# Additive attention: queries of a tile in another order, masked keys left out in the diagonal units

## The chip, the cores and the metric

The program runs on one NeuronCore of a Trainium2 chip (trn2). The metric is the device time of one execution, in microseconds; lower is better. Five engines work side by side, each through its own queue in order: TensorE (PE), VectorE (DVE), ScalarE (ACT), GpSimd (POOL) and SyncE (SP), which here only issues DMAs. They wait for each other through semaphores.

## What is computed

A model of four layers runs in one launch: a selective scan in four directions, a gated EMA block, linear attention and a spectral filter, and in the last layer additive attention and a mixture of eight experts. The change lies in the additive attention alone. Cut to it, the reference is:

```python
B, S, H, A = 8, 1024, 128, 16          # here B = 2 images, S = 4096 tokens
f = jnp.einsum('bih,ha->bia', x, W1[:h])
g = jnp.einsum('bjh,ha->bja', x, W1[h:])
t = jnp.tanh(f[:, :, None, :] + g[:, None, :, :] + b1)
scores = jnp.einsum('bija,a->bij', t, w2[:, 0]) + b2[0]
flag = jnp.tril(jnp.ones((n_seq, n_seq)), -1)      # only keys before the query
e = jnp.exp(scores) * flag
w = e / (jnp.sum(e, axis=-1, keepdims=True) + 1e-10)
return jnp.einsum('bij,bjh->bih', w, x)
```

For each pair of a query i and an earlier key j there are 16 tanh values. With 2 x 4096 x 4095 / 2 pairs the tanh is most of the work of this stage.

## The kernel before

**Layout.** The 8192 tokens form 64 tiles of 128 queries (P = 128). A partition of `g_rep` and `f_bias` is one of 8 query rows (R = 8) times one of 16 features (A = 16). So one addition of `g_rep` (keys along the free dimension) and one column of `f_bias` gives the tanh argument of 8 queries with many keys, and a tile of 128 queries takes 16 such additions. They are arranged as QG = 4 groups `g` of 4 slices `j`. Slice j of group g holds the queries 32 j + 8 g + (0 to 7) of the tile.

**A unit.** A unit is one tile of queries against up to SEG = 8 blocks of 128 keys. For each of its four groups:
- VectorE, `add` (L1941 to L1952): four `tensor_scalar` additions into a buffer `th`, of which there are three (TH = 3, in the trace two parts of `u_tok` and `th_own`). It waits until TensorE has read what stood in that buffer.
- ScalarE, `run` (L1878): one tanh in place over the four slices.
- TensorE, `run` (L1920): for each half of up to 512 keys and each slice j a matmul with the weights `w2[:, g, :]` (128 x 32), which sums over the 16 features and puts the scores of 8 queries into partitions 32 j + 8 g of `ps_s`. The four groups accumulate into the same 32 partitions; the other columns of `w2[:, g, :]` are zero.

Then ScalarE takes exp of the scores (L1869), TensorE turns them with transposes into `ps_e` (L1896), VectorE copies them out (`take`, L1962) and multiplies the block on the diagonal by the mask `later` (L1965), TensorE weighs the tokens with them (L1905), and VectorE collects the result in `a_acc` (L1974, L1977).

**Order.** Everything is unrolled, and each engine's order is written out by hand. exp of unit k - 1 stands behind tanh of group 1 of unit k; the transposes of k - 1 behind the scoring of group 1, its weighing behind the scoring of group 2. On VectorE the take of unit k - 2 stands behind the add of group 0, its collect behind the add of group 1. One step:

```python
for g in range(QG):
    add(this, k, g)
    if g == 0 and (k > 1 or before):
        take(this, before, k - 2)
    if g == 1 and (k > 1 or before):
        collect(this, before, k - 2)
```

First come the 64 diagonal units, in eight runs of eight: unit m of a run (m = 1 to 8) has m blocks of keys, of which the last one holds the diagonal. Then come 96 units below the diagonal, all with eight blocks.

**The last block** (L2004 to L2031) divides by the sums, turns `wn` back to channels by partitions, and adds to `xt`. It is a loop of eight iterations with two chunks of four 128x128 tiles each: VectorE writes two `wn`, TensorE makes eight transposes, VectorE adds two results. The layer norm of the expert block follows.

Of the kernel before, what the change touches and what calls it, by code (L numbers as in the profile page):

```python
# [9 lines left out]
ALU = mybir.AluOpType  # L10
AX_X = mybir.AxisListType.X

P = 128
# [4 lines left out]
CH = 512  # L18
# [1702 lines left out]
def additive_attention(nc, xt, cm, we, u):  # L1721
# [5 lines left out]
    QB = P // R  # L1727
# [3 lines left out]
    QG = 4  # L1731
    with ExitStack() as ctx:
# [81 lines left out]
        with ExitStack() as inner:  # L1814
# [20 lines left out]
            def runs(run, finish):  # L1835
# [11 lines left out]
                            before, x0 = this, x0 + SEG  # L1847
                finish(before)

            def unit(this, before, k):  # L1850


                x0, tile0, key0, diagonal = this if k >= 0 else before
                kk = k % SEG
                return x0 + kk, tile0 + kk, key0, kk + 1 if diagonal else SEG, diagonal

            with nc.Block() as block:
                @block.scalar
                def _(act):
                    act.preload_act_table(ACT.Tanh)  # L1860
                    act.sem_inc(e_turned, FREE)

                    def exp(this, before, k):
                        x, _, _, m, _ = unit(this, before, k)

                        act.wait_ge(scored, x * QG + (QG + TH))

                        act.wait_ge(e_turned, x + 1)
                        act.activation(e[k % 2][:, 0:m * P], ps_s[k % 2][:, 0:m * P], ACT.Exp,  # L1869
                                       bias=we("b2", 0)).then_inc(e_ready, 1)  # L1870

                    def run(this, before):
                        for k in range(SEG):
                            x, _, _, m, _ = unit(this, before, k)
                            for g in range(QG):
                                some = th[(x * QG + g) % TH][:, :, 0:m * P]
                                act.wait_ge(z_ready, x * QG + (g + 1))
                                act.activation(some, some, ACT.Tanh).then_inc(tanh_ready, 1)  # L1878
                                if g == 1 and (k > 0 or before):
                                    exp(this, before, k - 1)  # L1880

                    runs(run, lambda last: exp(None, last, -1))

                @block.tensor
                def _(pe):
# [23 lines left out]

                    def run(this, before):  # L1910
                        for k in range(SEG):
                            x, _, _, m, _ = unit(this, before, k)

                            pe.wait_ge(e_ready, x + 1)
                            for g in range(QG):
                                pe.wait_ge(tanh_ready, x * QG + (g + 1))
                                for h in range(0, m * P, CH):
                                    c = min(CH, m * P - h)
                                    for j in range(QG):
                                        mm = pe.matmul(ps_s[k % 2][32 * j:32 * (j + 1), h:h + c], w2[:, g, :],  # L1920
                                                       th[(x * QG + g) % TH][:, j, h:h + c],
                                                       start=(g == 0), stop=(g == QG - 1))
                                mm.then_inc(scored, 1)
                                if g == 1 and (k > 0 or before):
                                    turn(this, before, k - 1)
                                if g == 2 and (k > 0 or before):
                                    weigh(this, before, k - 1)
# [8 lines left out]
                def _(dve):  # L1936
# [4 lines left out]

                    def add(this, k, g):

                        x, tile, key0, m, _ = unit(this, None, k)
                        i = x * QG + g

                        dve.wait_ge(scored, i + 1)
                        for j in range(QG):

                            ins = dve.tensor_scalar(th[i % TH][:, j, 0:m * P], g_flat[:, bass.ds(key0 * P, m * P)],  # L1950
                                                    f_flat[:, bass.ds(tile * QB + (QG * j + g), 1)], None, ALU.add)
                        ins.then_inc(z_ready, 1)  # L1952

                    def take(this, before, k):

                        x, _, _, m, diagonal = unit(this, before, k)
                        dve.wait_ge(e_turned, x + (1 + FREE))

                        dve.wait_ge(o_mul, x + 1)
                        whole = m - 1 if diagonal else m  # L1960
                        if whole > 0:
                            ins = dve.tensor_copy(et[k % 2][:, 0:whole, :], ps_e[:, 0:whole, :])  # L1962
                        if diagonal:

                            ins = dve.tensor_tensor(et[k % 2][:, whole, :], ps_e[:, whole, :], cm("later"), ALU.mult)  # L1965
                        ins.then_inc(et_ready, 1)

                    def collect(this, before, k):
# [26 lines left out]
        with ExitStack() as inner:  # L1995
# [8 lines left out]
            with nc.Block() as block:  # L2004
# [18 lines left out]
                def _(pe):  # L2023
                    with pe.Fori(0, NC // 2) as i:
                        for s in range(2):
# [1 line left out]

                            pe.wait_ge(wn_ready, t + 1)
                            for j in range(CH // P):
                                mm = pe.transpose(ps_x[s][:, j * P:(j + 1) * P], wn[s][:, j, :], cm("ident"))  # L2030
                            mm.then_inc(x_mul, 1)  # L2031


# [419 lines left out]
```

## Time and profile before

| | |
|---|---|
| median of 3 runs | 8610.46 us (8610.40 to 8627.96) |
| the profiled execution | 8619.73 us, its span 8617.8 us |
| mean granted TensorE clock in it | 0.932 of 2.4 GHz |
| TensorE busy | 7143.3 us (83%) |
| VectorE busy | 6866.0 us (80%) |
| ScalarE busy | 5208.8 us (60%) |
| GpSimd busy | 3444.0 us (40%) |

The shares are means over stages with different limits. The additive attention is the part from 6177 us to 8261 us; GpSimd and the DMA queues have nothing to do in it. A time in a row of the timeline is the start of an instruction in us from the start of the span; the duration of one instruction can overlap the next one on its engine, so the distance of two starts is what it takes of the engine's time.

### The profile page before, as it was taken

How to read it: one execution, taken by the hardware profiler on the slowest of the kernel's cores; microseconds unless marked ns; L12 is line 12 of the kernel's file. 1: busy time of each engine (PE TensorE's matmuls, PEld its weight loads, DVE VectorE, ACT ScalarE, POOL GpSimd, SP SyncE). 2: the span in 40 equal slices, each digit the busy share in tenths (PEclk: the TensorE clock that was granted, in tenths of full speed). 3: DMA queues.
4: the chain of work that ended last, by engine and by line, in shares of the span. 5: the costliest groups of instructions: out<-in, count | busy, mean ns of one | idle time of the engine just before them, and what ended most of it. 6: DMA issues, size and time to landing. Idle time of an engine off the chain costs nothing. (4 is left out here: it accounts for less than half of the span.)

```text
span 8617.8 us, 98199 instructions
## 1 busy us (share of the span) xinstructions
PE 7143.3 (83%) x27680; PEld 3578.7 (42%) x27680; DVE 6866.0 (80%) x8721; ACT 5208.8 (60%) x6486; POOL 3444.0 (40%) x1486
## 2 busy tenths in 40 slices
PE   6899988987999999996659999999776677777767
PEld 2333333333333333332428999998333232232243
DVE  6999999986999999995565665565588888888857
ACT  2555555553555555553334555554599999999931
POOL 2999999990999999991000000000000000000000
PEclk9999999998899999998879999999899999999979
DMA  1323333320333233330012333332000000000000
GB/s 68 106 103 106 103 106 109 106 89 18 109 107 105 103 109 108 104 105 5 0 55 49 53 53 51 53 53 60 23 1 1 1 1 1 1 1 1 1 3 17
DMA packets 223747, 483.97 MB, mean 56 GB/s; under 512 B 21784, under 2 KB 95768, under 8 KB 221600
## 3 DMA queue, kind: packets, MB, share of 16 engines
q1 hardware_dynamic: 223424, 480.13, 18.9%
q8 instruction: 146, 2.39, 0.1%
q14 instruction: 177, 1.45, 0.1%
HBM read 461.17 MB, written 18.87 MB: 56 GB/s over the span
## 5 line engine op out<-in xcount | busy, mean ns | idle before, releaser
L578 DVE TENSOR_TENSOR_SCAN h_b<-ps_da_b,state_b,dbx_b 128x512 f32<-128x512 f32 x2048 | 2481.4, 1265 | 20.7 <-PE ps_y_b L406 18.1
L614 POOL TENSOR_TENSOR h_b<-h_b,c_all_b 128x1024 f32<-128x1024 f32 x1024 | 2395.5, 2358 | 112.8 <-ACT state_b L476 111.9
L489 ACT ACTIVATE ps_da_b<-delta_b,neg_a_b 128x512 f32<-128x512 f32 x2048 | 1403.5, 690 | 1521.6 <-DVE h_b L578 1509.9
L406 PE MATMUL ps_y_b<-h_b,common_sb 128*128 128x512 f32 x4096 | 2120.4, 656 | 141.4 <-ACT y_b L481 131.6
L406 PEld LDWEIGHTS ps_y_b<-h_b,common_sb 128*128 128x128 f32 x4096 | 794.3, 206 | 1461.6 <-issue 1242.1
L1878 ACT ACTIVATE u_tok<-u_tok 128x4096 f32<-128x4096 f32 (+5 forms) x427 | 1300.9, 3118 | 15.1 <-DVE u_tok L1950 14.4
L1950 DVE TENSOR_SCALAR u_tok<-g_rep,f_bias 128x1024 f32<-128x1024 f32 (+7 forms) x1708 | 1009.6, 656 | 222.3 <-PE ps_s L1920 220.0
L1667 DVE TENSOR_TENSOR v_lo<-s_ps_v,v_hi 128x512 fp32r<-128x512 f32 x1024 | 693.0, 692 | 571.4 <-ACT v_hi L1638 568.7
L1920 PE MATMUL ps_s<-u_tok,w 128*32 128x512 f32 (+3 forms) x6152 | 698.7, 568 | 384.7 <-ACT u_tok L1878 384.1
L1638 ACT ACTIVATE v_hi<-s_ps_v 128x512 fp32r<-128x512 f32 x1024 | 613.7, 600 | 658.9 <-PE s_ps_v L1574 601.1
L602 POOL TENSOR_TENSOR dbx_b<-u_b,b_all_b 128x1024 f32<-128x1024 f32 x384 | 904.9, 2357 | 0.2
L552 DVE TENSOR_TENSOR dbx_b<-u_b,ps_b_b 128x1024 f32<-128x1024 f32 x640 | 769.2, 1202 | 86.2 <-PE ps_b_b L394 69.8
L1878 ACT ACTIVATE th_own<-th_own 128x4096 f32<-128x4096 f32 (+7 forms) x213 | 663.6, 3116 | 7.4 <-DVE th_own L1950 7.0
L1950 DVE TENSOR_SCALAR th_own<-g_rep,f_bias 128x1024 f32<-128x1024 f32 (+5 forms) x852 | 504.0, 655 | 108.4 <-PE ps_s L1920 107.9
L1920 PE MATMUL ps_s<-th_own,w 128*32 128x512 f32 (+3 forms) x3064 | 348.9, 568 | 189.4 <-ACT th_own L1878 188.9
L1920 PEld LDWEIGHTS ps_s<-u_tok,w 128*32 128x32 f32 x6152 | 165.7, 109 | 784.1 <-issue 403.1
L394 PE MATMUL ps_b_b<-bc_rows_b,common_sb 16*128 16x512 f32 x640 | 378.0, 671 | 52.8 <-DVE dbx_b L552 52.8
L394 PE MATMUL ps_b_b<-bc_rest_b,common_sb 16*128 16x512 f32 x640 | 382.4, 680 | 39.6 <-DVE dbx_b L552 39.2
L1573 PE MATMUL s_ps_o<-v_lo,phi_hi 128*128 128x512 f32 x1024 | 410.6, 401 | 0.0
L1572 PE MATMUL s_ps_o<-v_hi,phi_hi 128*128 128x512 f32 x1024 | 409.8, 400 | 0.0
L1572 PE MATMUL s_ps_v<-m_hi,x_hi 128*128 128x512 f32 x1024 | 405.9, 396 | 3.5 <-DVE x_lo L1654 3.5
L1574 PE MATMUL s_ps_o<-v_hi,phi_lo 128*128 128x512 f32 x1024 | 407.3, 398 | 0.0
(330 smaller groups left out, 9081.7 us busy)
## 6 DMA issues: line engine op xcount, KB each, us to landing
c_all_b<-bc_rows SPq DMA_DIRECT2D x512, 512.0 KB, 3.6
b_all_b<-bc_rows SPq DMA_DIRECT2D x384, 256.0 KB, 3.4
phi_in<-phi_table SPq DMA_DIRECT2D x256, 256.0 KB, 4.8
spectrum<-x_spec SPq DMA_DIRECT2D x32, 256.0 KB, 4.6
spec_in<-spectrum SPq DMA_DIRECT2D x64, 128.0 KB, 2.7
xt<-in_x_cm_dram SPq DMA_DIRECT2D x4, 1024.0 KB, 7.9
x_spec<-in_m_plus_dram SPq DMA_DIRECT2D x4, 1024.0 KB, 7.2
x_spec<-in_m_minus_dram SPq DMA_DIRECT2D x4, 1024.0 KB, 10.2
```

What stands on the lines that cost most here:

```text
L394: pe.matmul(ps_b[i % 2][:, :], bass.AP(tensor=pick.tensor, offset=pick.offset, ap=[list(pick.ap[0]), [0, P]]), rows[s][0:NS, :], start=Tru ...
L406: pe.matmul(ps_y[:, half, :], cm("ident"), h[H_AT[n]][:, half, :], start=(n == 0), stop=(n == NS - 1)).then_inc(y_summed, 1)
L489: act.activation(da[half][:, :], delta[s][:, half, :], ACT.Exp, scale=neg_a[:, k, half, n:n + 1]).then_inc(da_ready, 1)
L552: dve.tensor_tensor(dbx[n % NR][:, :, :], u[s][:, :, :], halves(ps_b[i % 2][:, :], 2), ALU.mult).then_inc(dbx_ready, 1)
L578: dve.tensor_tensor_scan(h[r][:, half, order], da[half][:, order], dbx[n % NR][:, half, order], state[:, k % 2, half, n:n + 1], ALU.mult, ...
L602: pool.tensor_tensor(dbx[n % NR][:, :, :], u[s][:, :, :], halves(b_all[j // NB][:, j % NB, :], 2), ALU.mult).then_inc(pool_dbx_ready, 1)
L614: pool.tensor_tensor(h[H_AT[n]][:, :, :], h[H_AT[n]][:, :, :], halves(c_all[n // NQ % NR][:, n % NQ, :], 2), ALU.mult).then_inc(hc_ready, 2)
L1572: pe.matmul(out, hi_a.bitcast(R32), hi_b.bitcast(R32), start=start, stop=False)
L1667: dve.tensor_tensor(v_lo[n % 2][:, :, j, :].bitcast(R32), ps_v[j][:, :].rearrange("p (k e) -> p k e", k=4), v_hi[n % 2][:, :, j, :], ALU.s ...
L1878: act.activation(some, some, ACT.Tanh).then_inc(tanh_ready, 1)
L1920: mm = pe.matmul(ps_s[k % 2][32 * j:32 * (j + 1), h:h + c], w2[:, g, :], th[(x * QG + g) % TH][:, j, h:h + c], start=(g == 0), stop=(g == ...
L1950: ins = dve.tensor_scalar(th[i % TH][:, j, 0:m * P], g_flat[:, bass.ds(key0 * P, m * P)], f_flat[:, bass.ds(tile * QB + (QG * j + g), 1)], ...
```

## The change

Queries change their places. Group g now holds the queries of group 3 - g, and slice and group swap roles: slice j of group g holds the queries 32 (3 - g) + 8 j + (0 to 7). So group 0 holds the last 32 queries of a tile, group 3 the first 32. In a diagonal unit the queries of group g never look at the last 32 g keys, and `reach` leaves these out: the add, the tanh and the scoring matmuls of group g cover m x 128 - 32 g keys. In `ps_s` partition 32 j + 8 n + r (n = 3 - g) now holds query 32 n + 8 j + r of the tile, where before it held query 32 j + 8 n + r. The mask is read in that order, and the last block puts the rows back: in place of each transpose stands an fp32 matmul with the identity read with its columns reordered.

```diff
@@ -1847,6 +1847,14 @@
                             before, x0 = this, x0 + SEG
                 finish(before)

+            def reach(m, diagonal, g):
+
+                return m * P - (g * 32 if diagonal else 0)
+
+            def by_row(ap):
+
+                return ap.rearrange("p (j g r) -> p j g r", j=QG, g=QG)
+
             def unit(this, before, k):


@@ -1871,9 +1879,9 @@

                     def run(this, before):
                         for k in range(SEG):
-                            x, _, _, m, _ = unit(this, before, k)
+                            x, _, _, m, diagonal = unit(this, before, k)
                             for g in range(QG):
-                                some = th[(x * QG + g) % TH][:, :, 0:m * P]
+                                some = th[(x * QG + g) % TH][:, :, 0:reach(m, diagonal, g)]
                                 act.wait_ge(z_ready, x * QG + (g + 1))
                                 act.activation(some, some, ACT.Tanh).then_inc(tanh_ready, 1)
                                 if g == 1 and (k > 0 or before):
@@ -1909,15 +1917,16 @@

                     def run(this, before):
                         for k in range(SEG):
-                            x, _, _, m, _ = unit(this, before, k)
+                            x, _, _, m, diagonal = unit(this, before, k)

                             pe.wait_ge(e_ready, x + 1)
                             for g in range(QG):
                                 pe.wait_ge(tanh_ready, x * QG + (g + 1))
-                                for h in range(0, m * P, CH):
-                                    c = min(CH, m * P - h)
+                                keys = reach(m, diagonal, g)
+                                for h in range(0, keys, CH):
+                                    c = min(CH, keys - h)
                                     for j in range(QG):
-                                        mm = pe.matmul(ps_s[k % 2][32 * j:32 * (j + 1), h:h + c], w2[:, g, :],
+                                        mm = pe.matmul(ps_s[k % 2][32 * j:32 * (j + 1), h:h + c], w2[:, QG - 1 - g, :],
                                                        th[(x * QG + g) % TH][:, j, h:h + c],
                                                        start=(g == 0), stop=(g == QG - 1))
                                 mm.then_inc(scored, 1)
@@ -1941,14 +1950,15 @@

                     def add(this, k, g):

-                        x, tile, key0, m, _ = unit(this, None, k)
+                        x, tile, key0, m, diagonal = unit(this, None, k)
                         i = x * QG + g
+                        keys = reach(m, diagonal, g)

                         dve.wait_ge(scored, i + 1)
                         for j in range(QG):

-                            ins = dve.tensor_scalar(th[i % TH][:, j, 0:m * P], g_flat[:, bass.ds(key0 * P, m * P)],
-                                                    f_flat[:, bass.ds(tile * QB + (QG * j + g), 1)], None, ALU.add)
+                            ins = dve.tensor_scalar(th[i % TH][:, j, 0:keys], g_flat[:, bass.ds(key0 * P, keys)],
+                                                    f_flat[:, bass.ds(tile * QB + (QG * (QG - 1 - g) + j), 1)], None, ALU.add)
                         ins.then_inc(z_ready, 1)

                     def take(this, before, k):
@@ -1962,7 +1972,8 @@
                             ins = dve.tensor_copy(et[k % 2][:, 0:whole, :], ps_e[:, 0:whole, :])
                         if diagonal:

-                            ins = dve.tensor_tensor(et[k % 2][:, whole, :], ps_e[:, whole, :], cm("later"), ALU.mult)
+                            ins = dve.tensor_tensor(by_row(et[k % 2][:, whole, :]), by_row(ps_e[:, whole, :]),
+                                                    cm("later").rearrange("p (g j r) -> p j g r", j=QG, g=QG), ALU.mult)
                         ins.then_inc(et_ready, 1)

                     def collect(this, before, k):
@@ -2027,7 +2038,9 @@

                             pe.wait_ge(wn_ready, t + 1)
                             for j in range(CH // P):
-                                mm = pe.transpose(ps_x[s][:, j * P:(j + 1) * P], wn[s][:, j, :], cm("ident"))
+                                mm = pe.matmul(ps_x[s][:, j * P:(j + 1) * P], wn[s][:, j, :],
+                                               cm("ident").rearrange("p (j g r) -> p g j r", j=QG, g=QG),
+                                               start=True, stop=True)
                             mm.then_inc(x_mul, 1)

```

On ScalarE, where the attention starts: the table load and the units of one and two blocks (`u_tok` and `th_own` are the three `th` buffers, `ae` is the exp). Before:

```order
-L1860 ACT_TABLE_LOAD
-L1878 ACTIVATE u_tok<-u_tok 128x4x128 x2
-L1878 ACTIVATE th_own<-th_own 128x4x128
-L1878 ACTIVATE u_tok<-u_tok 128x4x128
-L1878 ACTIVATE u_tok<-u_tok 128x4x256
-L1878 ACTIVATE th_own<-th_own 128x4x256
-L1869 ACTIVATE ae<-ps_s,we_sb 128x128
-L1878 ACTIVATE u_tok<-u_tok 128x4x256 x2
```

And now:

```order
+L1868 ACT_TABLE_LOAD
+L1886 ACTIVATE u_tok<-u_tok 128x4x128
+L1886 ACTIVATE u_tok<-u_tok 128x4x96
+L1886 ACTIVATE th_own<-th_own 128x4x64
+L1886 ACTIVATE u_tok<-u_tok 128x4x32
+L1886 ACTIVATE u_tok<-u_tok 128x4x256
+L1886 ACTIVATE th_own<-th_own 128x4x224
+L1877 ACTIVATE ae<-ps_s,we_sb 128x128
+L1886 ACTIVATE u_tok<-u_tok 128x4x192
+L1886 ACTIVATE u_tok<-u_tok 128x4x160
```

The number of instructions and their order are the same; the second to fourth tanh of a unit are shorter by 32, 64 and 96 keys in each of four slices.

On VectorE, the units of three and four blocks (`et` is the turned exp, `a_acc` the collected sum). Before:

```order
-L1950 TENSOR_SCALAR th_own<-g_rep,f_bias 128x384 x4
-L1965 TENSOR_TENSOR et<-ps_e,common_sb 128x128
-L1950 TENSOR_SCALAR u_tok<-g_rep,f_bias 128x384 x4
-L1974 COPY a_acc<-aps_o 128x129
-L1950 TENSOR_SCALAR u_tok<-g_rep,f_bias 128x384 x4
-L1950 TENSOR_SCALAR th_own<-g_rep,f_bias 128x384 x4
-L1950 TENSOR_SCALAR u_tok<-g_rep,f_bias 128x512 x4
-L1962 COPY et<-ps_e 128x128
```

And now:

```order
+L1960 TENSOR_SCALAR th_own<-g_rep,f_bias 128x384 x4
+L1975 TENSOR_TENSOR et<-ps_e,common_sb 128x128
+L1960 TENSOR_SCALAR u_tok<-g_rep,f_bias 128x352 x4
+L1985 COPY a_acc<-aps_o 128x129
+L1960 TENSOR_SCALAR u_tok<-g_rep,f_bias 128x320 x4
+L1960 TENSOR_SCALAR th_own<-g_rep,f_bias 128x288 x4
+L1960 TENSOR_SCALAR u_tok<-g_rep,f_bias 128x512 x4
+L1972 COPY et<-ps_e 128x128
```

Again only widths differ, and the multiplication by the mask stands where it stood. In the last block TensorE's rows keep their place too; the transpose of `wn` and the matmul that takes its place are both listed as a matmul of 128x128, once for each tile.

## Rows read from the trace of the kernel before

**Rows 1.** Busy time of each engine in the diagonal units and in those below.

```profile
core 0: us, PE busy (x) PEld busy (x) DVE busy (x) ACT busy (x) POOL busy (x), PEclk, DMA share, GB/s
6177.00:6780.00 603.00, 421.02 (x3912) 179.30 (x3912) 518.71 (x1215) 568.33 (x321) 0.00 (x0) 0.97 0.00 1
6780.00:8222.00 1442.00, 1020.43 (x8448) 428.86 (x8448) 1174.46 (x1720) 1440.02 (x480) 0.00 (x0) 1.00 0.00 1
```

**Rows 2.** ScalarE's timeline: start us, us, instruction, [idle before and releaser].

```profile
6384.91 3.63 ACT L1878 ACTIVATE th_own<-th_own 128x4096 f32<-128x4096 f32 x1
6388.42 3.63 ACT L1878 ACTIVATE u_tok<-u_tok 128x4096 f32<-128x4096 f32 x1
...
6475.09 0.63 ACT L1878 ACTIVATE th_own<-th_own 128x512 f32<-128x512 f32 x1
6475.60 0.63 ACT L1878 ACTIVATE u_tok<-u_tok 128x512 f32<-128x512 f32 x1
6477.34 1.11 ACT L1869 ACTIVATE ae<-ps_s,we_sb 128x1024 f32<-128x1024 f32 x1 [1.11 <-PE ps_s L1920]
...
6482.33 1.06 ACT L1878 ACTIVATE u_tok<-u_tok 128x1024 f32<-128x1024 f32 x1 [1.19 <-DVE u_tok L1950]
...
6484.96 1.06 ACT L1878 ACTIVATE th_own<-th_own 128x1024 f32<-128x1024 f32 x1 [0.81 <-DVE th_own L1950]
...
6493.67 1.92 ACT L1878 ACTIVATE th_own<-th_own 128x2048 f32<-128x2048 f32 x1 [0.22 <-DVE th_own L1950]
```

**Rows 3.** VectorE's timeline of the fifth run of eight units.

```profile
6478.13 0.87 DVE L1950 TENSOR_SCALAR th_own<-g_rep,f_bias 128x128 f32<-128x128 f32 x4
6478.92 1.13 DVE L1950 TENSOR_SCALAR u_tok<-g_rep,f_bias 128x256 f32<-128x256 f32 x4
6479.97 1.08 DVE L1962 COPY et<-ps_e 128x896 f32<-128x896 f32 x1
...
6483.40 0.29 DVE L1974 COPY a_acc<-aps_o 128x129 f32<-128x129 f32 x1 [1.10 <-PE aps_o L1905]
...
6530.40 2.74 DVE L1950 TENSOR_SCALAR u_tok<-g_rep,f_bias 128x1024 f32<-128x1024 f32 x4 [0.52 <-PE ps_s L1920]
6533.06 0.82 DVE L1962 COPY et<-ps_e 128x640 f32<-128x640 f32 x1
```

**Rows 4.** TensorE's timeline where unit 8 ends.

```profile
6471.74 1.93 PE L1920 MATMUL ps_s<-u_tok,w 128*32 128x512 f32 x16 [1.56 <-ACT u_tok L1878]
6473.59 1.83 PE L1905 MATMUL aps_o<-xtok,et 128*128 128x129 f32 x14
6475.35 1.92 PE L1920 MATMUL ps_s<-u_tok,w 128*32 128x512 f32 x16
...
6478.51 1.09 PE L1896 MATMUL ps_e<-common_sb,ae 128*128 128x128 f32 x8 [0.80 <-ACT ae L1869]
```

**Rows 5.** Groups of instructions in the diagonal part: busy us, mean ns, idle before.

```profile
L1965 DVE TENSOR_TENSOR et<-ps_e,common_sb 128x128 f32<-128x128 f32 x63 | 17.7, 282 | 0.0
```

**Rows 6.** TensorE's and VectorE's timelines, last units and last block.

```profile
8203.39 2.05 PE L1905 MATMUL aps_o<-xtok,et 128*128 128x129 f32 x16
...
8225.97 3.69 PE L1905 MATMUL aps_o<-xtok,et 128*128 128x129 f32 x16 [1.32 <-DVE et L1962]
...
8235.14 0.69 DVE L2020 TENSOR_TENSOR xt<-xt,aps_x 128x512 f32 x1 [0.16 <-PE aps_x L2030]
8235.75 1.28 DVE L2014 TENSOR_TENSOR wn<-a_acc,rden 128x512 f32 x2
...
8236.49 1.97 PE L2030 MATMUL aps_x<-common_sb,wn 128*128 128x128 f32 x8 [1.49 <-DVE wn L2014]
```

**Rows 7.** Busy time and granted clock in two short stretches.

```profile
8230.00:8232.00 2.00, 0.00 (x0) 0.00 (x0) 0.77 (x2) 0.00 (x0) 0.00 (x0) 1.00 0.00 0
8234.00:8236.00 2.00, 0.99 (x5) 0.59 (x3) 1.55 (x3) 0.00 (x0) 0.00 (x0) 0.50 0.00 0
```

**Rows 8.** TensorE's timeline in the layer norm behind the attention.

```profile
8261.14 6.61 PE L929 MATMUL n3f_psm<-xt,common_sb 128*128 x8 [1.94 <-PEq L73]
...
8271.02 3.60 PE L929 MATMUL n3f_psm<-xt,common_sb 128*128 x8
```

## The prediction

> **What bounds the kernel now.** I read the busy time by stretches first, because the change touches one stage of a long program. The stage of additive attention runs from 6177 to 8231 us, and its diagonal units fill 6177 to 6780 [rows 1]. There ScalarE is busy 568.3 of 603 us, VectorE 518.7, TensorE 421.0. In the units below the diagonal (6780 to 8222) ScalarE is busy 1440 of 1442 us; the change leaves these alone. So the reader is to see a ScalarE that is the bound, and in the diagonal part about 34.7 us in which it is not.
>
> Where those idle microseconds lie comes from the timeline of ScalarE [rows 2]. One run of eight diagonal units (m = 1 to 8 key blocks) repeats eight times, every 75.3 us. ScalarE waits seven times in each, four of which are shown: 1.11 us before the exp of the eighth unit, 1.19 and 0.81 us in the two-block unit, 0.22 us ahead of the four-block unit; the other three are 0.42, 0.39 and 0.26. From there to the end of the eighth unit it never waits. Units 4 to 8 are therefore paced by ScalarE, the stretch from the end of unit 8 to the end of unit 3 by something else.
>
> What that is, VectorE's and TensorE's timelines say [rows 3, 4]. TensorE scores group 2 of unit 8 at 6471.74, weighs at 6473.59, and only then scores group 3, at 6475.35 to 6477.27; the exp waits for that. Then come exp, the eight transposes (6478.51), VectorE's copy (6479.97), the weighing, and VectorE's collect at 6483.40, behind which its next adds stand in order. From 6483.40 until the four-block unit VectorE works almost without a pause: it sets the pace there.
>
> **What the change removes.** In each of 64 diagonal units, groups 1, 2 and 3 lose 32, 64 and 96 keys of each of four slices: 4 x 192 = 768 elements per partition, on ScalarE's tanh and VectorE's add alike, and 192 columns per slice on TensorE. No instruction disappears; each only gets shorter.
>
> ScalarE's price of an element: tanh of 4096 starts 3.51 us before its successor (6384.91 to 6388.42), tanh of 512 starts 0.51 us before its own (the two of 6475) [rows 2]; that is 3.00 us over 3584 elements, 0.837 ns. So a unit saves 0.643 us of ScalarE. VectorE's: four adds of 1024 take 2.66 us from start to start (6530.40 to 6533.06), four of 128 take 0.79 (6478.13 to 6478.92) [rows 3], which is 0.521 ns an element, 0.40 us a unit. TensorE's: 1024 columns from 6471.74 to 6473.59, 1.8 ns a column [rows 4].
>
> Now one run of eight units, by who sets the pace:
> - Units 4 to 7, ScalarE: 4 x 0.643 = 2.57 us. Does VectorE take over? In unit 4 it needs 16 adds of 0.398 us and 0.6 us for take and collect, 6.97, and 6.57 afterwards; ScalarE needs 4 x 1.80 and an exp of about 0.5, 7.7, and 7.0 afterwards. It does not, and it is further off in larger units.
> - Unit 8 up to its third tanh: (32 + 64) x 4 x 0.837 ns = 0.32 us. The saving on the fourth tanh (0.32) is lost, because TensorE's third scoring and the weighing stand ahead of the fourth scoring. TensorE gives 64 and 96 fewer columns instead, 0.29 us.
> - The copy at 6479.97 stands behind adds which shrink by (64 + 96) x 4 x 0.521 ns = 0.33 us, but cannot start before the transposes end at 6479.60. Between 0 and 0.33; I take 0.20.
> - From 6483.40 on, VectorE: groups 2 and 3 of unit 2 and 1 to 3 of unit 3 lose 352 x 4 elements, 0.73 us.
>
> Sum 4.11 us, times 8 is 33 us. The first run has no unit 8 ahead of it and the last one is followed by full units; each moves this by less than half a microsecond. The bounds: all of it at ScalarE's price, 41.1 us; all at VectorE's, 25.6 us.
>
> One rule of the Trainium skill bears on the adds. By "VectorE: DVE Perf Modes", section "Mode 2×_2P", an fp32 tensor_scalar in SBUF gets two results a cycle if its outermost dimension can be halved. The new widths are all even, so by that rule the slope of 0.521 ns holds. Were it lost, the third rival below would be the outcome.
>
> **What it adds.** The mask multiplication (64 times, 0.282 us [rows 5]) reads its mask in runs of eight elements. No row shows this; between nothing and double. Only units 1 to 3 have VectorE on the path, so double would cost 24 x 0.28 = 6.7 us. I take nothing, since the number of elements is the same.
>
> The last block replaces 64 transposes by 64 real fp32 matmuls with a reordered identity. TensorE is on the path here. In an iteration it takes 1.97 us for eight transposes, VectorE adds the second half after them (8235.14), multiplies the next pair (8235.75), and TensorE starts again at 8236.49 [rows 6]. So every microsecond more in a burst lengthens each of eight iterations. The nearest rows for eight matmuls with 128x128 weights are the weighings of 129 columns: 2.05 us at 2.4 GHz (8203.39) and 3.69 us for the last one (8225.97) at mostly 1.2 GHz [rows 6]. Against 1.97 this is +0.08 or +1.72 us an iteration: +0.6 or +13.8 us in all. Which one depends on the clock. In 8234 to 8236, where TensorE does only transposes, the granted clock is 0.50 (1.2 GHz); in 8230 to 8232, just after the burst of 3.69 us of ordinary matmuls, it is 1.00 (2.4 GHz) [rows 7]. I read from this that the first burst runs at 1.2 GHz and the others at 2.4: 1.72 + 7 x 0.08 = 2.3 us. Then the layer norm that follows begins at the full clock as well: its first eight matmuls took 6.61 us, later ones 3.60 [rows 8], a gain between 0 and 3.0 us, of which I take 2.3. Net nothing.
>
> The Trainium skill, "TensorE: Matmul & The Clock Gate", section "Part 4: PE-mode transpose", says that the full clock does not engage for transposes. The trace agrees as far as it goes (0.50 throughout that block). By the rule real matmuls give 2.3 us, without it 13.8.
>
> The reading of the identity in runs of eight elements is again not in the trace; between nothing and double the burst at full clock, 8 x 2.05 = 16.4 us. I take nothing, as the runs are read along one row of SBUF.
>
> **The sum.** The profiled execution took 8619.73 us (span 8617.8), 9.3 us above the median of 8610.46 and inside the runs shown (to 8627.96). I put the difference on the median: 8610.5 - 33 + 0 = 8578 us, rounded. The granularity of these measurements is about 0.2%, 17 us.
>
> **The rivals.**
> - The clock stays at 1.2 GHz in the last block (or the identity's order costs as much): 8610.5 - 33 + 13.8 = 8591 us. For it: the block's gaps of 1.49 us between bursts [rows 6]. Against it: the clock of 1.00 after one such burst. 22%.
> - VectorE or TensorE paces all diagonal units after the change, and only VectorE's saving counts, with the low clock in the block: -25.6 + 13.8, 8599 us. For it: VectorE is busy 86% of the diagonal part. Against it: the balance in unit 4. 9%.
> - Slower: adds whose width is no multiple of 128 lose their speed and go at the price of a two-source operation, 0.69 us for 512 elements (8235.14) against 0.282 for 128 [rows 5, 6], 1.07 ns an element. Groups 1 to 3 hold 393,216 elements over the 64 units; 0.55 ns more each is 215 us. VectorE's 518.7 - 25.6 + 215 is 708 us, more than the 603 of the stretch, so the kernel would come to about 8715 us. It breaks even once VectorE gains 603 - 493 = 110 us of work. All existing widths are multiples of 128, so the rows can't exclude it. 3%.
> - Every saving at ScalarE's price and the layer norm's clock on top: -41 - 1, 8569 us. 6%.
> - The masked work is not on the path at all and nothing moves: 8610 us, against which stands a ScalarE without gaps from unit 4 on. 2%.
> - My forecast, 8578 (its own range 8570 to 8586): 58%.
>
> **How the numbers follow.** The range goes from 8566 (beyond the fourth rival's sum) to 8600 (first and second rival). Faster by over 0.2%, which is below 8593: forecast 58, fourth rival 6, and 17 of the first rival's 22, 81%. Within 0.2%: 5 + 9 + 2 = 16%. Slower: 3%.
>
> **What would show it.** Diagonal runs every 71.2 us instead of 75.3; tanh of 4x32 near 0.3 us, 4x992 near 3.5; adds of 32 columns near 0.15 us from start to start; ScalarE still without a wait from unit 4 to unit 8; ScalarE's wait before the exp of unit 8 longer, about 1.2 to 1.4 us. In the last block 128 records instead of 64, a period of 3.5 us at clock 1.00, or 5.2 us at 0.50. I am wrong if ScalarE begins to wait for VectorE in units 4 to 8, if adds of odd widths keep a price above 0.52 ns, or if the last block falls between the two periods in a way that neither clock explains.

## The result and the profile after

| | before | after |
|---|---|---|
| median | 8610.46 us | 8579.47 us (8575.67 to 8592.96, 5 runs) |
| ratio | | 0.9961, 95% interval 0.9948 to 0.9975 |
| the profiled execution | 8619.73 us, span 8617.8 | 8592.96 us, span 8591.1 |

The median fell by 31 us (0.36%; the interval of the ratio says 0.25 to 0.52%); 8578 us was forecast. The profiled execution of after is the slowest of its five, so I compare stretch by stretch. Busy time first, the page's line with the busy us, share and instructions of each engine.

```profile
PE 7127.5 (83%) x27744; PEld 3585.2 (42%) x27744; DVE 6837.8 (80%) x8721; ACT 5165.3 (60%) x6486; POOL 3441.9 (40%) x1486
```

Over the whole program ScalarE worked 43.5 us less and VectorE 28.2 us less. TensorE has 64 records more, since a transpose is one record and an fp32 matmul two. The diagonal units, which answer to the first row of [rows 1]:

```profile
core 0: us, PE busy (x) PEld busy (x) DVE busy (x) ACT busy (x) POOL busy (x), PEclk, DMA share, GB/s
6173.00:6746.00 573.00, 404.88 (x3916) 181.86 (x3920) 491.40 (x1216) 528.25 (x322) 0.00 (x0) 0.96 0.00 1
```

They take 573 us for 603, and ScalarE has 44.8 us without work in them where it had 34.7: its work shrank by 40.1 us, the stretch by 30. Its timeline around the end of the first run of eight units shows the prices and the waits [rows 2]:

```profile
6230.88 3.50 ACT L1886 ACTIVATE th_own<-th_own 128x3968 f32<-128x3968 f32 x1
6234.27 1.00 ACT L1877 ACTIVATE ae<-ps_s,we_sb 128x896 f32<-128x896 f32 x1
...
6241.65 0.63 ACT L1886 ACTIVATE th_own<-th_own 128x512 f32<-128x512 f32 x1
6242.16 0.52 ACT L1886 ACTIVATE u_tok<-u_tok 128x384 f32<-128x384 f32 x1
6243.96 1.11 ACT L1877 ACTIVATE ae<-ps_s,we_sb 128x1024 f32<-128x1024 f32 x1 [1.27 <-PE ps_s L1929]
...
6246.37 1.06 ACT L1886 ACTIVATE u_tok<-u_tok 128x1024 f32<-128x1024 f32 x1 [0.73 <-DVE u_tok L1960]
6248.56 0.95 ACT L1886 ACTIVATE u_tok<-u_tok 128x896 f32<-128x896 f32 x1 [1.14 <-DVE u_tok L1960]
...
6258.67 1.91 ACT L1886 ACTIVATE th_own<-th_own 128x2048 f32<-128x2048 f32 x1
```

A tanh of 3968 elements takes 3.39 us of its time (6230.88 to 6234.27) against 3.51 for 4096; by the price of 0.837 ns an element it is 3.40. VectorE in the same place [rows 3]:

```profile
6243.96 0.74 DVE L1960 TENSOR_SCALAR u_tok<-g_rep,f_bias 128x64 f32<-128x64 f32 x4 [1.43 <-PE ps_s L1929]
6244.62 0.67 DVE L1960 TENSOR_SCALAR th_own<-g_rep,f_bias 128x32 f32<-128x32 f32 x4
6245.20 1.13 DVE L1960 TENSOR_SCALAR u_tok<-g_rep,f_bias 128x256 f32<-128x256 f32 x4
...
6249.69 0.29 DVE L1985 COPY a_acc<-aps_o 128x129 f32<-128x129 f32 x1 [1.16 <-PE aps_o L1913]
6249.93 1.01 DVE L1960 TENSOR_SCALAR th_own<-g_rep,f_bias 128x192 f32<-128x192 f32 x4
...
6256.96 1.67 DVE L1960 TENSOR_SCALAR th_own<-g_rep,f_bias 128x512 f32<-128x512 f32 x4
```

Four adds of 64 columns take 0.66 us, four of 32 take 0.58; by 0.521 ns an element from 0.79 for 128 it is 0.66 and 0.59. The adds whose width is no multiple of 128 keep their speed.

The starts of the exp of an eighth unit cut the diagonal part into runs; the first is counted from ScalarE's table load. Seven of them took 74.95, 75.25, 75.25, 75.24, 75.25, 75.26 and 76.43 us before, and 70.96, 70.41, 72.41, 70.90, 72.40, 70.90 and 72.39 now; the eighth, which ends in full units, 79.60 and 75.61. What makes three of the new ones 1.5 to 2 us longer shows in TensorE's timeline of the first and the second turn from unit 8 to unit 1 [rows 4]:

```profile
6247.60 2.05 PE L1913 MATMUL aps_o<-xtok,et 128*128 128x129 f32 x16 [1.13 <-DVE et L1975]
...
6318.02 3.58 PE L1913 MATMUL aps_o<-xtok,et 128*128 128x129 f32 x16 [1.13 <-DVE et L1975]
```

The same weighing takes 2.05 us at 2.4 GHz and 3.58 at mostly 1.2 GHz, and VectorE's collect and all behind it waits. Before, this happened once in seven turns (76.43), now three times.

The granted clock is behind the smaller differences too. In the five runs of 75.25 us TensorE is at half clock for part of units 2 and 3, as in the first of these lines, of before. Now it is so in every run behind the one of 70.41; the second line is the next one without a slow weighing, of 70.90 us:

```profile
6263.60:6266.00 2.40, 2.35 (x16) 0.20 (x8) 2.35 (x7) 2.40 (x3) 0.00 (x0) 0.50 0.00 0
6386.78:6457.68 70.90, 50.13 (x504) 22.49 (x496) 60.80 (x151) 65.57 (x40) 0.00 (x0) 0.98 0.00 1
```

The last block [rows 6, 7] and the layer norm behind it [rows 8]:

```profile
8191.02 2.05 PE L1913 MATMUL aps_o<-xtok,et 128*128 128x129 f32 x16 [1.32 <-DVE et L1972]
8196.43 3.79 PE L2041 MATMUL aps_x<-common_sb,wn 128*128 128x128 f32 x16 [3.36 <-DVE wn L2025]
8201.71 3.78 PE L2041 MATMUL aps_x<-common_sb,wn 128*128 128x128 f32 x16 [1.49 <-DVE wn L2025]
8206.98 2.05 PE L2041 MATMUL aps_x<-common_sb,wn 128*128 128x128 f32 x16 [1.49 <-DVE wn L2025]
...
8228.68 5.39 PE L929 MATMUL n3f_psm<-xt,common_sb 128*128 x8 [1.94 <-PEq L73]
```

```profile
8196.00:8200.00 4.00, 3.57 (x16) 3.49 (x16) 1.66 (x3) 0.00 (x0) 0.00 (x0) 0.50 0.00 0
8207.00:8211.00 4.00, 2.51 (x20) 2.32 (x21) 3.04 (x5) 0.00 (x0) 0.00 (x0) 1.00 0.00 0
```

In the last block two bursts run at 1.2 GHz, then six of 2.05 us at 2.4 GHz, with the period of 3.54 us.

### The profile page after: what moved, and what is told of

Read it like the earlier page. It is cut to its first block and busy times, and to the rows that moved or that the text cites. A ratio compares the mean times of both kernels' runs of the same rounds, so it can differ in the third digit from the quotient of the medians.

```text
span 8591.1 us, 98327 instructions
## 1 busy us (share of the span) xinstructions
PE 7127.5 (83%) x27744; PEld 3585.2 (42%) x27744; DVE 6837.8 (80%) x8721; ACT 5165.3 (60%) x6486; POOL 3441.9 (40%) x1486
## 5 line engine op out<-in xcount | busy, mean ns | idle before, releaser
L614 POOL TENSOR_TENSOR h_b<-h_b,c_all_b 128x1024 f32<-128x1024 f32 x1024 | 2392.8, 2355 | 112.2 <-ACT state_b L476 111.7
L1886 ACT ACTIVATE u_tok<-u_tok 128x4096 f32<-128x4096 f32 (+13 forms) x427 | 1267.7, 3033 | 19.4 <-DVE u_tok L1960 19.1
L1960 DVE TENSOR_SCALAR u_tok<-g_rep,f_bias 128x1024 f32<-128x1024 f32 (+17 forms) x1708 | 992.2, 646 | 217.5 <-PE ps_s L1929 215.6
L1929 PE MATMUL ps_s<-u_tok,w 128*32 128x512 f32 (+11 forms) x6152 | 685.1, 559 | 370.8 <-ACT u_tok L1886 370.6
L1886 ACT ACTIVATE th_own<-th_own 128x4096 f32<-128x4096 f32 (+8 forms) x213 | 645.5, 3031 | 8.9 <-DVE th_own L1960 8.5
L1960 DVE TENSOR_SCALAR th_own<-g_rep,f_bias 128x1024 f32<-128x1024 f32 (+17 forms) x852 | 495.5, 645 | 106.0 <-PE ps_s L1929 105.7
L1929 PE MATMUL ps_s<-th_own,w 128*32 128x512 f32 (+6 forms) x3064 | 342.5, 559 | 182.1 <-ACT th_own L1886 182.1
```

What stands on the lines that cost most here:

```text
L614: pool.tensor_tensor(h[H_AT[n]][:, :, :], h[H_AT[n]][:, :, :], halves(c_all[n // NQ % NR][:, n % NQ, :], 2), ALU.mult).then_inc(hc_ready, 2)
L1960: ins = dve.tensor_scalar(th[i % TH][:, j, 0:keys], g_flat[:, bass.ds(key0 * P, keys)], f_flat[:, bass.ds(tile * QB + (QG * (QG - 1 - g) + ...
```

## The experiments

The table has one line for each kernel: the runs of eight diagonal units without a slow weighing, ahead of the eighth run; the attention from its table load to the reciprocal ahead of the last block; from there to the first matmul of the layer norm; from there to the router's maximum; from there to the end of the span; and the time.

| kernel | run | attention | last block | layer norm, router | experts | time, us |
|---|---|---|---|---|---|---|
| before | 75.25 | 2054.7 | 29.8 | 79.7 | 277.0 | 8610.5 |
| changed | 70.4 to 70.9 | 2021.8 | 33.9 | 78.3 | 284.2 | 8579.5 |
| e1, order only | 74.8 to 75.3 | 2054.1 | 32.0 | 78.8 | 282.8 | 8615.8 |
| e2, transposes | 70.4 to 71.0 | 2021.6 | 29.8 | 79.5 | 280.5 | 8582.7 |
| e3, tanh only | 72.1 to 72.4 | 2030.8 | 31.9 | 78.5 | 279.2 | 8591.6 |
| e4, adds only | 74.0 to 74.5 | 2051.6 | 31.8 | 78.5 | 275.5 | 8606.7 |
| e5, plain matmul | 75.25 | 2054.6 | 32.1 | 78.5 | 283.7 | 8620.0 (one) |
| e6, up and down | 70.6 to 71.3 | 2020.7 | 31.9 | 78.5 | 279.2 | 8578.5 |
| e7, block ahead | 70.4 to 70.9 | 2023.0 | 24.2 | 76.8 | 286.3 | 8572.7 (one) |
| e8, e6 and e7 | 70.6 to 71.7 | 2024.1 | 24.6 | 76.8 | 275.5 | 8578.1 |
| e9, tanh and adds | 70.8 to 71.5 | 2024.8 | 33.9 | 78.7 | 283.0 | 8597.3 (one) |
| e10, matmul only | 74.4 to 74.9 | 2051.4 | 31.9 | 78.5 | 279.2 | 8602.4 (one) |
| e11, e7 again | 70.4 to 70.9 | 2021.7 | 25.1 | 77.0 | 280.6 | 8570.5 |

The attention of e4 and e9 holds 3.5 us of zeros that the other kernels do not write. The kernel of before, run again beside the experiments, took 8612.9 us (e1 to e4), 8610.3 (e5 to e8) and 8606.9 (e9 to e11); the ratios below are to these. The experts' column is the same code in all of them and goes from 275.5 to 286.3 us. So does the part ahead of the attention, from 6159.7 us (e10) to 6176.7 (before). The lengths of stretches are therefore the finer measure for an edit in the attention.

They are finer still between runs at the same granted clock. Here are runs of eight units in which it is 1.00 from end to end, one each of e1 (the changed kernel with nothing left out), e4, e3, e10, e9 and the changed kernel, in this order:

```profile
core 0: us, PE busy (x) PEld busy (x) DVE busy (x) ACT busy (x) POOL busy (x), PEclk, DMA share, GB/s
6543.11:6617.94 74.83, 51.37 (x504) 22.38 (x496) 64.13 (x152) 70.56 (x41) 0.00 (x0) 1.00 0.00 1
6247.07:6321.07 74.00, 51.37 (x504) 22.37 (x496) 61.19 (x151) 70.20 (x40) 0.00 (x0) 1.00 0.00 1
6382.84:6454.93 72.09, 51.44 (x504) 22.38 (x496) 63.72 (x151) 65.71 (x40) 0.00 (x0) 1.00 0.00 1
6234.12:6308.53 74.41, 48.86 (x504) 22.21 (x496) 63.96 (x151) 70.56 (x40) 0.00 (x0) 1.00 0.01 1
6393.78:6464.61 70.83, 51.44 (x504) 22.39 (x496) 60.83 (x151) 65.47 (x40) 0.00 (x0) 1.00 0.00 1
6243.96:6314.37 70.41, 48.88 (x504) 22.21 (x496) 60.61 (x151) 65.47 (x40) 0.00 (x0) 1.00 0.00 1
```

At full clock a run costs 74.83 us with nothing left out and 70.41 changed, a saving of 4.42 us. The 75.25 of before holds 0.42 us of the low clock.

**e1: the new order with nothing left out.**

```diff
-                return m * P - (g * 32 if diagonal else 0)
+                return m * P
```

> The changed kernel with nothing left out: queries in the new order, mask and last block as changed, but every group covers all m x 128 keys. My theory (only shorter tanh and adds save time, the reordering costs what the last block shows): the eight runs of diagonal units take 75.3 us each as before, and the time is 8610.5 + 4.1 (last block) - 1.5 (layer norm behind it) = 8613 us. The rival that the order by itself changes the pace of the units (through the mask read in runs of eight, or the weights taken in reverse) puts the runs off 75.3 us; if the order itself saved the time, the result would be near 8580.

Measured 8615.8 us, ratio 1.0006 (0.9996 to 1.0015), runs of 75.2 us but for one with a slow weighing (76.43), one of 74.83 at full clock and one of 75.33. The order alone gives and costs nothing in the units, the mask in runs of eight included; all of the gain is in the keys left out.

**e2: transposes in the last block.** The edit puts back the line with `pe.transpose`.

> The changed kernel with the transposes of before in the last block, so the rows of the output stand in the tile's new order and are not put back. My theory: the changed block costs 33.0 against 28.9 us, and the layer norm behind it gets back 1.5, so this kernel is 2.7 us faster than the changed one, 8577 us, with the layer norm's first eight matmuls at 6.6 us again. The rival that real matmuls pay for themselves through the clock gives 8579.5 or more.

Measured 8582.7 us, 0.9958 (0.9944 to 0.9972), not to be told from the changed kernel by time. It leaves out putting the rows back, so its output is in another order. By stretch, the block went back to 29.8 us, and the first eight matmuls of the layer norm take 6.16 us, between the 5.39 of the changed kernel and the 6.61 of before:

```profile
8199.16 1.97 PE L2041 MATMUL aps_x<-common_sb,wn 128*128 128x128 f32 x8 [1.49 <-DVE wn L2025]
...
8223.82 6.16 PE L929 MATMUL n3f_psm<-xt,common_sb 128*128 x8 [1.94 <-PEq L73]
```

Block and layer norm together are 109.3 us against 112.2 in the changed kernel, so there the matmuls cost 2.9 us net of what the clock gives back, where 2.7 was expected. But the changed kernel's profile has two bursts at 1.2 GHz; the six other kernels with only one (e1, e3, e4, e5, e6, e10) come to 110.3 to 110.8, a net cost of 1.0 to 1.5 us.

**e3 and e4: each engine's saving by itself.** In e3 the adds and matmuls take all keys, in e4 the tanh and the matmuls:

```diff
 e3:  -  keys = reach(m, diagonal, g)      # in add and in TensorE's run
      +  keys = m * P
 e4:  -  some = th[(x * QG + g) % TH][:, :, 0:reach(m, diagonal, g)]
      +  some = th[(x * QG + g) % TH][:, :, 0:m * P]
      -  keys = reach(m, diagonal, g)      # in TensorE's run
      +  keys = m * P
      +  dve.memset(th_own[:, :, :], 0.0)  # ahead of the first unit
```

> The changed kernel in which only the tanh is shorter; adds and scoring matmuls cover all keys, so that some masked scores come from values without tanh. My theory: ScalarE paces units 4 to 8, which gives 4 x 0.643 + 0.32 = 2.9 us in each of eight runs and nothing in units 1 to 3; with + 2.7 for the last block 8610.5 - 23 + 2.7 = 8590 us, and ScalarE's waits in units 1 to 3 grow by what its tanh shrinks. The rival that VectorE paces the diagonal units gives nothing: 8613 us. The rival that ScalarE's work counts in full gives -41 + 2.7, 8572 us.

> The changed kernel in which only the adds are shorter; tanh and scoring matmuls cover all keys, so masked scores come from older values of the buffer, and one buffer is filled with zeros once before the first unit, some 2 to 4 us. My theory: VectorE paces only units 1 to 3 and the stretch behind unit 8, which gives 0.2 + 0.73 to 0.2 + 1.3 us a run, 7.5 to 12 us in eight, and then + 2.7 for the last block and + 3 for the zeros: 8604 to 8609 us. The rival that VectorE paces all diagonal units gives 0.40 x 64 = 25.6 us: 8590 us.

e3: 8591.6 us, 0.9979 (0.9969 to 0.9988); a run at full clock is 72.09 us, 2.74 less than e1's, where 2.9 was expected. ScalarE's work in it shrank by 4.85 us (70.56 to 65.71); the other 2.1 us became waits. Before the exps of units 8 and 1 it waits 1.54 and 0.50 us, where before it waited 1.11 and 0.39:

```profile
6310.74 1.11 ACT L1877 ACTIVATE ae<-ps_s,we_sb 128x1024 f32<-128x1024 f32 x1 [1.54 <-PE ps_s L1929]
...
6315.73 0.95 ACT L1886 ACTIVATE u_tok<-u_tok 128x896 f32<-128x896 f32 x1 [1.19 <-DVE u_tok L1960]
6317.18 0.37 ACT L1877 ACTIVATE ae<-ps_s,we_sb 128x128 f32<-128x128 f32 x1 [0.50 <-PE ps_s L1929]
```

e4: 8606.7 us, 0.9991 (0.9981 to 1.0000); a run at full clock is 74.00 us, 0.83 less, and the zeros took 3.47 us. The times of both are where they were expected, and neither is near the rivals' 8613 and 8572 (e3) or 8590 (e4). By stretch e4 gave less than expected: without the zeros its attention is 6.6 us shorter than before, where 7.5 to 12 was expected.

**e9 and e10: TensorE's share.** e9 has full-width scoring matmuls, the zeros of e4 and the rest as changed; e10 has only the matmuls shorter.

> The changed kernel with full-width scoring matmuls; tanh and adds are shorter, so masked scores come from older values, and one buffer is filled with zeros before the first unit. A run without a slow weighing takes 75.25 us before and 70.41 in the changed kernel. My theory, that shorter matmuls give 0.29 us behind unit 8 and remove short waits of VectorE for TensorE in units 2 and 3 (0.4 us): 70.7 to 71.1 us. The rival that all of the 4.84 us comes from tanh and adds: 70.4 us. The rival that TensorE was the real bound of the small units: above 72 us.

> The changed kernel with full-width tanh and adds and only the scoring matmuls shorter. My theory: 0.3 to 0.7 us less a run, 74.6 to 74.95 us against 75.25; the 768 elements of tanh and add are where the rest is. The rival that TensorE sets the pace of the small units: below 74 us. It also shows whether shorter matmuls alone raise the number of slow weighings behind unit 8, which is one in seven before and three in seven in the changed kernel: one in seven here if it hangs on the length of a run, three if it hangs on TensorE's smaller load.

e9: 70.83 us at full clock, 0.42 above the changed kernel. e10: 74.41 us at full clock, 0.42 below e1, and 74.7 to 74.9 in its other runs without a slow weighing; the full-clock run is just under the range expected, which was reckoned from 75.25. So the 4.42 us of a run are 2.74 for tanh, 0.83 for adds and 0.42 for matmuls; they nearly add, to 3.99. The rival that tanh and adds make all of it (70.4 in e9) is out, and so is the rival that TensorE sets the pace (above 72 in e9, below 74 in e10).

In the whole attention, though, e9 without its zeros takes 2021.4 us and the changed kernel 2021.8: in these executions the slow weighings took back what the shorter matmuls gave. On what makes a weighing slow neither reading won. e10 has one in seven, as if the length of a run decided, but e9, with runs as short as the changed kernel's, has none.

**e5: real matmuls in the kernel of before.**

```diff
-    mm = pe.transpose(ps_x[s][:, j * P:(j + 1) * P], wn[s][:, j, :], cm("ident"))
+    mm = pe.matmul(ps_x[s][:, j * P:(j + 1) * P], wn[s][:, j, :], cm("ident"), start=True, stop=True)
```

> The kernel of before with one edit: real matmuls with the identity in its usual order in place of the transposes of the last block. My theory: the real matmuls raise the clock, whatever the order in which the identity is read; one or two bursts of 3.4 to 3.8 us, then 2.05 us each, the block 2.2 to 4.1 us longer than before and the layer norm behind it 0.9 to 1.5 us shorter. The rival that the reordered reading adds time of its own gives bursts below 2.05 us here. The rival that it was the earlier part of the changed kernel that set the clock gives 3.7 us for all eight.

TensorE's timeline of e5 in the last block:

```profile
8225.58 3.67 PE L2030 MATMUL aps_x<-common_sb,wn 128*128 128x128 f32 x16 [3.36 <-DVE wn L2014]
8230.74 2.05 PE L2030 MATMUL aps_x<-common_sb,wn 128*128 128x128 f32 x16 [1.49 <-DVE wn L2014]
```

The block costs 2.3 us more than before and the layer norm 1.2 less, both as expected. The clock comes with the real matmuls, not with the rest of the change, and 2.05 us with the identity in its usual order says that the reordered reading is free.

**e6: units of a run in the order 1, 3, 5, 7, 8, 6, 4, 2.**

```diff
+                at = (0, 2, 4, 6, 7, 5, 3, 1)[kk] if diagonal else kk
-                return x0 + kk, tile0 + kk, key0, kk + 1 if diagonal else SEG, diagonal
+                return x0 + kk, tile0 + at, key0, at + 1 if diagonal else SEG, diagonal
```

> The changed kernel with the eight units of each diagonal run in the order 1, 3, 5, 7, 8, 6, 4, 2 key blocks instead of 1 to 8. My theory: ScalarE needs 65.7 us for a run and now waits 4.7, because a unit of eight blocks is followed by one of one block, and TensorE's clock falls there in three of seven turns. In this order the turn disappears, with its waits of 1.27 and 1.14 us and the slow weighings; units 4, 2, 1 and 3 keep some wait for VectorE, 1.5 to 3 us a run. Runs of 67.2 to 69 us instead of 71.4 on average, together 19 to 34 us: 8579.5 - 25 = 8555 us. The rival that ScalarE's waits come from VectorE's total work in the small units moves them together and leaves them: no change, 8579 us.

Measured 8578.5 us, 0.9960 (0.9947 to 0.9974), a run still 70.9 us: my expectation was wrong, and the time is the rival's. ScalarE's timeline of e6 in the small units:

```profile
6304.47 0.69 ACT L1878 ACTIVATE ae<-ps_s,we_sb 128x512 f32<-128x512 f32 x1 [0.60 <-PE ps_s L1930]
...
6308.52 0.52 ACT L1887 ACTIVATE th_own<-th_own 128x384 f32<-128x384 f32 x1 [0.75 <-DVE th_own L1961]
...
6312.14 1.48 ACT L1887 ACTIVATE th_own<-th_own 128x1536 f32<-128x1536 f32 x1 [1.00 <-DVE th_own L1961]
...
6318.66 4.46 ACT L1887 ACTIVATE u_tok<-u_tok 128x2560 f32<-128x2560 f32 x2 [1.03 <-DVE u_tok L1961]
```

The waits of 1.27 and 1.14 us at the turn are gone and no weighing is slow, but ScalarE waits 4.8 to 5.5 us a run, where the changed kernel's runs without a slow weighing have 4.9 and 5.3; the waits now stand in units 4, 2, 1, 3 and ahead of unit 5, most of them for VectorE. TensorE's clock falls here too: scoring 352 columns took 1.40 us in e6 (6315.22) and 0.80 us in the second run of the changed kernel (6256.02). e8 has the same attention, and there its runs went up from 70.56 us at a mean clock of 0.98 to 71.67 at 0.90. So VectorE's total work in the small units, which is the rival's cause, is not all of what holds e6 back.

**e7, e8, e11: VectorE makes the next `wn` before it adds the previous result.** In place of VectorE's loop of the last block stands (shortened):

```diff
+ for t in range(NC + 1):
+     if t < NC:
+         dve.tensor_tensor(wn[t % 2][:, :, :], acc[...], inside(part, P), ALU.mult).then_inc(wn_ready, 1)
+     if t > 0:
+         dve.wait_ge(x_mul, t)
+         dve.tensor_tensor(x, x, ps_x[(t - 1) % 2][:, :], ALU.add).then_inc(x_added, 1)
```

> The changed kernel with a last block in which VectorE makes the next wn before it adds the previous result, so that TensorE does not wait for it. My theory: the block is a chain in which each engine waits for the other; ahead, VectorE sets the pace with 16 x 1.3 us = 21 us at full clock, against 28.3 to 31.9 us now, and TensorE would with 16 x 1.85 = 30 us if the clock stayed low. The block becomes 6 to 10 us shorter. The rival that the loop's own cost or the clock decides gives less than 3 us.

> Both edits of the two kernels before in one, as the version that should beat the kernel before and the changed one. If the two gains add, 8555 - 8 = 8547 us, a ratio to the kernel of before of 0.9925; between 8538 and 8560. If VectorE's total work in the small units is the bound, 8571 us.

> The kernel with the last block made ahead, timed: 24.2 us for the block as in its profile, 7.7 to 9.7 us less than with the block as changed. Expected 8579.5 - 9 = 8571 us, a ratio of 0.995 to 0.9955 to the kernel of before. If the rest of the program swallows the gain, 8579 us.

TensorE's timeline of e7 in the last block:

```profile
8184.94 5.51 PE L2039 MATMUL aps_x<-common_sb,wn 128*128 128x128 f32 x32 [3.04 <-DVE wn L2024]
8190.94 2.36 PE L2039 MATMUL aps_x<-common_sb,wn 128*128 128x128 f32 x16 [0.48 <-DVE wn L2024]
8193.48 2.36 PE L2039 MATMUL aps_x<-common_sb,wn 128*128 128x128 f32 x16 [0.18 <-DVE wn L2024]
```

Two chunks every 2.54 us for 3.54; the block takes 24.2 us (e7) and 25.1 us (e11) for 32 to 34, and is below the 29.8 of the transposes too. The layer norm is 1.3 to 1.5 us shorter as well, so that both together gain 8 to 11 us. e11 was timed at 8570.5 us, as expected, but its ratio of 0.9960 (0.9946 to 0.9974) to the runs of before beside it is above the 0.995 to 0.9955 expected. e8 took 8578.1, ratio 0.9954 (0.9941 to 0.9968), where 8547 was expected and 8571 if e6's gain did not come: a miss, as e6 was. By stretch the gain of some 9 us is shown; by time neither can be told from the changed kernel, whose interval they share.

## Why the prediction was right, and where it missed

The forecast was -33 us for the attention and nothing for the rest. The profiles give -32.9 for the attention, +4.1 for the last block and -1.4 for the layer norm, -30.2 together; the medians differ by 31.0. The mechanism was right, but the number for the attention is closer than its parts, since three errors in it cancel. At full clock a run gives 4.42 us and not 4.11, which is 35.4 in eight and not 33. The eight runs gave 31.3: most of the other 4 us went to the low clock, for which the forecast has no term. And the attention's very last weighing, which no term covers either, was 1.6 us shorter. That these cancel is luck.

- **ScalarE's, VectorE's prices** (0.837 and 0.521 ns an element) held, as the rows of after show, and so did the adds' speed at widths that are no multiple of 128. "VectorE: DVE Perf Modes", section "Mode 2×_2P", of the Trainium skill, by which an fp32 tensor_scalar in SBUF gets two results a cycle if its outermost dimension is even, agrees with this trace down to 32 columns (0.58 us for four). The third rival is out.
- **Units 4 to 8 paced by ScalarE.** Held: from the start of unit 4 to the exp of unit 8 the second run took 58.93 us before (6267.92 to 6326.85) and 55.70 now (6258.67 to 6314.37), 3.23 less; 2.57 + 0.32 + 0.29 = 3.18 was forecast. Between full-clock runs of e1 and of the changed kernel it is 3.13, and e3 gave 2.66 of it by tanh alone, e10 0.26 by TensorE, for which 0.29 was taken. No wait of ScalarE stands inside units 4 to 8.
- **The stretch behind unit 8: mis-sized.** The forecast has 0.20 + 0.73 = 0.93 us a run. From that exp to the start of unit 4 it is 16.32 us before and 14.71 now (6243.96 to 6258.67), 1.61 less, but 0.33 of that is the low clock of before: e1 at full clock has 15.99, so the change itself gives 1.28. The copy behind the transposes came 0.33 us earlier (2.30 us behind the exp for 2.63), all of the range of which 0.20 was taken. From VectorE's collect to unit 4's first add it is 7.27 us for e1's 8.16, 0.89 for a term of 0.73; e4 gives 0.66 of this and e10 0.16, so the term lacks the short waits of VectorE for TensorE's scoring.
- **Not forecast: the low clock in the small units.** Three of the new runs lose 1.5 us by a weighing behind unit 8 at mostly 1.2 GHz, and all from the third on lose 0.5 us by scoring at 1.2 GHz; before, it was one slow weighing and 0.42 us in five runs. Against full-clock runs the second to the seventh run lose 6.9 us together now and 3.7 before. The mean of the seven runs above is 71.5 us, where 71.2 was forecast.
- **Not forecast: the last weighing of the attention,** 2.05 us and not 3.69. It varies between executions: e7 and e11, the same kernel, have 3.29 and 2.05.
- **The last block: the step "the first burst runs at 1.2 GHz and the others at 2.4" failed in the profile of the changed kernel,** where two bursts were slow: +4.1 instead of +2.3. In e1, e3, e4, e6 and e10, with the same block, and in e5, with the identity in its usual order, one was, and the block cost 2.0 to 2.3 us more than before; e9 has two. The layer norm gave back 1.4 us in the changed kernel and not 2.3. The first rival, a clock that stays low, did not come: +13.8 was its price.
- **Transposes and the clock.** e5 and e2 are the two halves of one test: with real matmuls the clock is 1.00 from the second or third burst on, with transposes it stays at 0.50, and all eight bursts take 1.97 us. The rule of the Trainium skill, "TensorE: Matmul & The Clock Gate", section "Part 4: PE-mode transpose", that the full clock does not engage for transposes, agrees with both.

What stays open is why the weighing behind unit 8 is slow at the same three turns in the changed kernel, e2, e7 and e11, once in before, e1, e4, e5 and e10, twice in e3, and never in e9, e6 and e8. Each kernel has one trace, e7 and e11 are two of the same. It is neither the length of a run alone nor TensorE's load alone.

## What to carry to other kernels

When an element is left out of a chain of three engines, price it on each of them and ask unit by unit which one sets the pace there; the three shares nearly added here (4.0 of 4.4 us a run), and the total was between "all at the slowest engine's price" and "all at the second's". A block in which two engines hand a result back and forth is worth restructuring before its instructions are: computing one step ahead gave some 9 us, where the choice between transpose and matmul moved 1 to 3. A reordering of unequal units need not remove the waits in the small ones: here it moved them. And before two stretches are compared, compare their granted clocks: 0.4 of the 4.8 us between two runs of eight units was the clock and not the change.

## What the runs showed of the hardware

- 64 transposes replaced by 64 fp32 matmuls of 128x128 cost 2 to 4 us in a loop of 28 us, and not the factor of nearly two that the same clock would give (3.7 against 1.97 us a burst), because the granted clock went from 0.50 to 1.00.
- A moving operand read in runs of eight fp32 elements cost nothing: 2.05 us a burst in both orders.
- A half clock in part of the small units cost a run 0.42 us before (75.25 for 74.83) and 0.49 in the changed kernel (70.90 for 70.41), with ScalarE's and VectorE's work the same within 0.2 us; a slow weighing cost 1.5 us.
- The same code behind the attention took from 275.5 us (e8) to 286.3 us (e7), and 280.6 in e11, which is e7 again. In the changed kernel it took 7.2 us more than before, with VectorE's work equal and TensorE at a mean clock of 0.85 for 0.89:

```profile
8306.93:8591.10 284.17, 213.12 (x576) 101.00 (x576) 189.38 (x534) 38.84 (x81) 0.00 (x0) 0.85 0.05 15
```

  For before the same view gives 276.96 us, 202.20 us of TensorE and 189.36 us of VectorE. These 7.2 us are as large as a quarter of the effect that was measured.
